# A state-space block on one core: TensorE's list, with the contraction directly behind the pair of broadcasts and the output products at other steps

### What does this kernel compute?

```python
xr, gate = jnp.split(x @ W_in.T, 2, axis=-1)
xr = xr + t_emb[:, None, :]
xc = silu(causal_depthwise_conv(xr, W_conv, taps=4) + b_conv)
mu, var = xc.mean(-1), xc.var(-1)
xn = (xc - mu) / jnp.sqrt(var + 1e-05) * ln_g + ln_b
Bm, Cm, dt = jnp.split(xn @ W_xproj.T, 3, axis=-1)
dt = jnp.tanh(dt @ W_dt.T + b_dt) * 0.01
Ad = 1.0 + dt * (-jnp.tanh(A_log))
Bd = Bm * jnp.minimum(norm(xn), 1.0)
def step(h, (ad, bd, xt, ct)):            # 1024 steps in sequence
    h = jnp.clip(h * ad[:, :, None] + bd[:, :, None] * xt[:, None, :], -10.0, 10.0)
    return h, jnp.einsum('bd,bdh->bh', ct, h)
y = ys + D * xn
out = x + y * silu(gate) @ W_out.T
```

### What was edited?

The contraction moves from the steps with `t % 4 == 1` to those with `t % 4 == 0`, where the pair stands too; it comes directly behind the pair. Four entries of the tables change: the fourth part of XR1 stands at step 19 and not 18, and the fourth and the seventh output product at 14 and 21 and not at 15 and 20. At step 11 the transposes of `to_channels` stand ahead of the output product. At one step the list has the order of the code: pair, contraction, transposes, input quad XR0, output product, XR1, second `to_channels`, gates.

```diff
-XR0_AT, XR1_AT, OUT_AT = (5, 6, 7, 8), (14, 15, 16, 18), (10, 11, 12, 15, 18, 19, 20, 22)
+XR0_AT, XR1_AT, OUT_AT = (5, 6, 7, 8), (14, 15, 16, 19), (10, 11, 12, 14, 18, 19, 21, 22)
 GATE0_AT, GATE1_AT = (23, 24, 26, 27), (28, 30, 31, 31)
...
                             bring_pair(k + 1, np_, 0)
-                    if t == 1 and back:
+                    if t == 0 and back:
                         contract(k - 1, SLOTS - 1)
-                    if t % 4 == 1 and t > 1 and scan:
+                    if t % 4 == 0 and t > 0 and scan:
                         contract(k, t // 4 - 1)
                     if t == 1 and front2a:
                         to_tokens(k, 0)
...
+                    if t == 11 and front2b:
+                        to_channels(k, np_, 0)
                     if t in OUT_AT and back:
                         out_part(k - 1, OUT_AT.index(t))
-                    if t == 11 and front2b:
-                        to_channels(k, np_, 0)
                     if t == 17 and front2b:
                         select(k, np_)
```

### What did one profiled run look like?

The page is one execution under the profiler, slowest core; times in us unless marked ns, Lnnn a source line. Parts: engine busy times, 40 slices in busy tenths (PEclk is TensorE's granted clock), DMA queues, the critical chain, the costliest instruction groups (busy, mean ns, idle before and its releaser), DMA issues.

```text
span 1551.2 us, 31051 instructions
## 1 busy us (share of the span) xinstructions
PE 1456.5 (94%) x9824; PEld 887.2 (57%) x9824; DVE 1371.9 (88%) x2492; ACT 978.9 (63%) x2471; POOL 910.9 (59%) x793
## 2 busy tenths in 40 slices
PE   4568999999999999999999999999999999998884
PEld 4455665655556656555566665555665665554431
DVE  3218999999999999999999999999999999999993
ACT  3566666676776676766766766667667666675200
POOL 2235766666667666666677666666776666666211
PEclk8679999999999999999999999999999999999886
DMA  5113333333333333333333333233333333333300
GB/s 193 44 40 71 66 68 83 70 69 68 72 78 70 74 82 69 70 68 70 78 74 71 82 73 69 67 68 83 67 73 82 75 67 68 69 76 73 74 15 20
DMA packets 159936, 110.46 MB, mean 71 GB/s; under 512 B 74864, under 2 KB 142704, under 8 KB 159744
## 3 DMA queue, kind: packets, MB, share of 16 engines
q1 hardware_dynamic: 159872, 109.73, 31.9%
HBM read 32.10 MB, written 8.39 MB: 26 GB/s over the span
## 4 chain that ended last, share of the span: by engine, by line
DVE 81%; issue 9%; PE 5%; ACT 3%; POOL 1%; DMA 0%; SPq 0%; POOLq 0%; DVEq 0%; ACTq 0%
DVE w L889 43%; DVE g L894 34%; PE b_bank L338 2%; ACT taps L617 2%; DVE u L813 1%; PE o_ps L415 1%; DVE var L783 0%; DMA w_in_s<-w_in_d 0%; PE o_ps L526 0%; PE xb L363 0%; PE y_ps L378 0%; DVE bcd_part L799 0%; DVE var L787 0%; ACT xc L607 0%; DVE u_parts L819 0%
## 5 line engine op out<-in xcount | busy, mean ns | idle before, releaser
L889 DVE SCALAR_TENSOR_TENSOR w<-g,par,xb 128x512 f32<-128x512 f32 x1024 | 765.2, 747 | 50.0 <-PE xb L363 13.9
L894 DVE TENSOR_SCALAR g<-w 128x512 f32<-128x512 f32 x1024 | 551.2, 538 | 25.8
L338 PEld LDWEIGHTS b_bank<-x_t,w_in_s 128*128 128x128 f32 x2048 | 258.9, 198 | 89.2 <-issue 76.8
L617 ACT ACTIVATE taps<-b_bank,vec_s 128x128 f32<-128x128 f32 x1024 | 271.2, 413 | 48.2 <-PE b_bank L338 48.2
L338 PE MATMUL b_bank<-x_t,w_in_s 128*128 128x128 f32 x2048 | 285.2, 288 | 15.4 <-ACT taps L617 10.9
L378 PE MATMUL y_ps<-g,cw 128*32 128x512 f32 x2048 | 278.3, 616 | 5.3 <-DVE g L894 5.2
L401 PE MATMUL o_ps<-w_out_s,yg 128*128 128x512 f32 x512 | 276.3, 635 | 3.4 <-POOL yg L927 3.4
L221 POOL TENSOR_TENSOR cv<-taps 128x512 f32<-128x512 f32 x61 | 73.4, 1204 | 314.4 <-ACT xc L607 297.5
L363 PE MATMUL xb<-xs,uw 64*128 64x512 bf16 x1024 | 225.5, 437 | 19.5 <-DVE w L889 18.9
L363 PEld LDWEIGHTS xb<-xs,uw 64*128 64x128 bf16 x1024 | 73.1, 139 | 212.4 <-DVE w L889 101.4
L224 POOL TENSOR_TENSOR cv<-cv,taps 128x512 f32<-128x512 f32 x122 | 152.8, 1252 | 9.6
(11 more groups left out here) (105 smaller groups left out, 1650.4 us busy)
## 6 DMA issues: line engine op xcount, KB each, us to landing
xs<-parts SPq DMA_DIRECT2D x512, 128.0 KB
x_in<-x_d SPq DMA_DIRECT2D x32, 256.0 KB
x_gin<-x_d SPq DMA_DIRECT2D x32, 256.0 KB
uw<-u_turned SPq DMA_DIRECT2D x512, 4.0 KB
x_res<-x_d SPq DMA_DIRECT2D x32, 256.0 KB
out_d<-o_sb SPq DMA_DIRECT2D x32, 256.0 KB
w_in_s<-w_in_d SPq DMA_DIRECT2D x4, 512.0 KB, 7.5
w_in_s<-w_in_d SPq DMA_DIRECT2D x1, 2048.0 KB, 10.9
```

The source lines that it names most:

```text
L338: mm = pe.matmul(bank[:, TOK * s:TOK * s + TOK], w_in_s[:, c, col0 + chan(jh):col0 + chan(jh) + P], src[:, c, :], start=(c == 0), stop=(c ...
L617: last = act.activation(taps[quad][:, d, tap, :, HIST:HIST + T], b_bank[:, TOK * d:TOK * d + TOK].rearrange("p (b t) -> p b t", b=B), ACT. ...
L889: dve.scalar_tensor_tensor(out=w[:, :], in0=g[:, (t - 1) % RING, :], scalar=par[kp][:, 0, t:t + 1], in1=xb[t % XB][:, :], op0=ALU.mult, op ...
L894: dve.tensor_scalar(g[:, t % RING, :], w[:, :], LIM, -LIM, ALU.min, ALU.max).then_inc(clipped, 1)
```

### How fast was the old version?

| what | value |
|---|---|
| time, median of 3 runs | 1550.6 us (1549.4 to 1550.76) |
| profiled execution: its own time, its span | 1553.02 us, 1551.2 us |
| TensorE (PE) busy | 1456.5 us, 94% |
| VectorE (DVE) busy | 1371.9 us, 88% |
| ScalarE (ACT) busy | 978.9 us, 63% |
| GpSimd (POOL) busy | 910.9 us, 59% |
| chain that ended last | DVE 81%, issue 9%, PE 5%, ACT 3%, POOL 1% |
| line 889, `w`, x1024 | 765.2 us, 747 ns each; idle before it 50.0 us, of that 13.9 us ended by `xb` of line 363 |
| line 894, `g`, x1024 | 551.2 us, 538 ns each; idle before it 25.8 us |
| line 401, output products, x512 | 276.3 us, idle before them 3.4 us |
| line 378, contraction, x2048 | 278.3 us, idle before it 5.3 us |

### Faster or slower?

Change in run time: +1.5%.

| | before | after |
|---|---|---|
| time, median of 4 runs | 1550.68 us (1549.4 to 1554.33) | 1575.2 us (1573.51 to 1576.58) |
| span of the profiled execution | 1551.2 us | 1574.8 us |
| mean period of a chunk (20 chunks, between VectorE's `var` of line 783) | 44.21 us | 45.02 us |

The changed kernel is slower: ratio 1.0154, 95% interval 1.0134 to 1.0174. The period grew by 0.81 us; 28 chunks of that are 23 us, nearly all of the difference of the spans (23.6 us).

A forecast was written before the change was run, and what follows sets the result against it. The prediction took VectorE's recurrence as the chain that ended last, with TensorE just ahead and hardly idle. A wait of 0.8 us in 28 chunks adds 22 us to the time before, giving 1573 us, range 1558 to 1580 us.

The forecast's parts named there:

- The delay ahead of GATE0: Ahead of GATE0's first part: XR1's last part ends 0.9 us later, so GATE0 starts near 728.25, not 727.35, TensorE idle.
- What it does to VectorE: At VectorE's read of the pair behind GATE0: waits 0.7 to 0.9 us per chunk, 28 x 0.8 = 22 us.
- some 0.1 us of slack: Between the end of the pair behind GATE0 and VectorE's read, 0.24 us apart: some 0.1 us absorbs delay.
- The contractions and the first tap products: Contractions find steps already clipped, so 1 us sooner costs nothing; ScalarE's later wait of over 2 us absorbs late tap products.
- TensorE's sum: TensorE's work per chunk: only order inside each stretch of two steps changes, so it stays within some 0.1 us.
- the strongest way to the other side: TensorE's new neighbours save over 1 us per chunk, covering the wait: about 1545 us; faster by over 0.2%, chance 0.07.
- VectorE's recurrence: Whole chunk before the change: the chain that ended last, with TensorE just ahead and hardly an idle moment.

### Why was the prediction right, and where it was loose?

The prediction said: the change is slower, 1573 us, because XR1's last part would end 0.9 us later, the tap products and `d_xn` of ScalarE with it, GATE0 behind them, and the pair behind GATE0, at a step where VectorE had almost no slack. Measured were 1575.2 us, a ratio of 1.0154 (1.0134 to 1.0174).

**The main cause.** The fourth part of XR1 (a group of TensorE's input projection) moved from between the output products of steps 18 and 19 to behind both. ScalarE must turn it into tap products and then write `d_xn` before TensorE may begin GATE0, the gate projection, in the same bank that `d_xn` empties. So TensorE stood idle ahead of GATE0 for 1.26 us of every chunk, before for 0.25 us. From the start of XR1's last part to the start of GATE0 it is 6.43 us before (720.92 to 727.35) and 6.42 us after (731.83 to 738.25): this loop has a fixed length as long as TensorE's own work fits into it (6.18 us before, 5.16 us after). Whatever stands ahead of XR1's last part instead of behind it is thus paid as idle time, here one output product. With this one number changed alone the kernel took 1575.23 us, and with it alone put back 1551.55 us.

**The delay ahead of GATE0.** Said: 0.9 us of new idle time. ScalarE's wait for XR1 grew from 1.04 to 1.94 us, just that. TensorE's stall grew by 1.01 us (0.25 to 1.26 us). With the late XR1 part alone it grew by 0.84 us, and with all the other moves alone by 0.15 us: that is work which the new order saved inside the loop and which was then waited away.

**What it does to VectorE.** Said: 0.7 to 0.9 us of waiting per chunk, 28 times 0.8 us, 22 us in all, since TensorE has nothing to give back later. VectorE waited 0.72 us at step 26, the period grew by 0.81 us, and the span by 23.6 us. The rest of the 0.81 us, some 0.1 us, is in VectorE's clips, which took 550 ns in the mean of 20 chunks, before 546 ns. Here the size is in part luck. The forecast took some 0.1 us of slack of VectorE off a delay of 0.9 us; that slack was there (the pair's end lay 0.24 us ahead of VectorE's read before, 0.11 us after). But since TensorE set the pace, as told below, the period grew by the stall of 1.01 us less the 0.20 us of TensorE's time that the new order saved. With XR1's last part alone late, stall and period both grew by 0.84 us. When GATE0's first two parts were put one step later, with XR1 as late as in the change, TensorE had the pair and a contraction to do meanwhile, and the kernel took 1551.18 us. This shows that the loss came through the stall ahead of the gate. That it reached VectorE by the pair queued behind the gate is seen in the trace (the 0.72 us), but this run does not tell it from a stall that lengthens a TensorE list which sets the pace anyway. Of the late tap products themselves a smaller cost stayed: 0.41 us of waiting at the next chunk's first transposes, not foreseen there.

**The contractions and the first tap products.** Said: neither costs. With XR1 put back, all the rest of the change was within the measurement (ratio 0.9997, 0.9988 to 1.0006). ScalarE waited 0.61 us for the late first tap products, and its later wait ahead of its `th` shrank from 2.75 to 1.94 us and so took that up, as forecast. Said of the contractions: their steps are clipped one to two microseconds earlier. In a chunk from the middle of the trace they started 2.3 to 3.6 us after the clip's end before, and still 1.05 us or more after it in the changed kernel.

**The loose step: TensorE's sum.** Said: the order inside a stretch changes its sum by some 0.1 us at most, and savings over 1 us would be needed to turn the result. The new order needs 0.2 us less per chunk (43.96 to 43.76 us). It could hardly show: with XR1 where it was, 0.15 us of it turned into a longer stall (0.25 to 0.40 us). With XR1's last part ahead of both products, the old order took 1544.87 us and the new one 1539.37 us. So the strongest way to the other side, that new neighbours save TensorE's time, was real in kind and one fifth of the size needed.

**What set the pace before.** The prediction had VectorE's recurrence as the chain that ended last, with TensorE just ahead. That is how the chain of waits reads, and it is not what set the pace. A kernel in the old order with XR1's last part earlier, which touches nothing of VectorE's, took 0.28 us less per chunk (43.93 us) and had TensorE busy for all of it; so the 44.21 us before were TensorE's 43.96 us of work and its 0.25 us of stall. If VectorE's list had set 43.93 us there, the new order with XR1's last part as early would have had that period too, unless its clips had become shorter by chance; it had 43.74 us, just what TensorE's work comes to. VectorE's busy time followed: 42.28 us of a chunk before, 42.02 us with XR1's last part first, 41.84 us in the new order with the same. Those 0.26 and 0.18 us are nearly the differences of the periods (0.28 and 0.19 us), and they are in the clips of line 894: over 20 chunks from the middle of each trace the mean clip took 546, 538 and 532 ns, 32 of them in a chunk; line 889 stayed at 747 ns. What stretches a clip is seen in the kernel before, VectorE first and GpSimd below:

```profile
703.62 1.31 DVE L894 TENSOR_SCALAR g<-w 128x512 f32<-128x512 f32 x1
```

```profile
703.37 1.27 POOL L919 TENSOR_TENSOR y_sum<-y_sum,d_xn 128x512 f32<-128x512 f32 x1 [2.94 <-ACT y_sum L584]
```

In this kernel the 349 clips with no GpSimd operation beside them took 0.41 to 0.43 us, the 675 others 0.60 us in the mean. The clip shown lasted until 704.93, past the end of GpSimd's operation at 704.64. The Trainium skill, GPSIMD Engine Reference, section Specifications, says that GpSimd's SBUF interfaces are shared with VectorE, with contention for VectorE's instructions in a two-port mode or with two SBUF inputs. The trace agrees so far: the clip reads and writes SBUF alone and took 0.88 us longer than the 0.43 us of one alone. It has one SBUF input, so only the two-port mode could apply, and no run here shows in which mode it ran. GpSimd's list hangs on ScalarE's and TensorE's, so a VectorE that runs ahead or behind meets it elsewhere: the longest clip of a chunk took some 1.3 us in the kernel before, some 1.05 us with XR1's last part first, and some 0.9 us in the new order with the same. That this is how VectorE settles at TensorE's period without a visible wait is argued from these sums and not shown by a run of its own.

### What carries over to other kernels?

When several engines run one list each, look for loops that leave an engine and come back to it (TensorE's part, ScalarE's work on it, TensorE's next use of the bank), and compare the loop's fixed length with the work placed inside it: a producer's last piece goes as early as it can, and whatever has no reader in a hurry goes behind it. A move of one piece by one slot can cost more than all the savings beside it (0.84 us of a chunk against 0.2 us here), and a stall ahead of a group also delays the short urgent operation queued behind the group. Before an order is judged neutral, the nearest stall must be looked at, since it swallows any saving made inside its loop.

### What did the runs show that was not expected?

- A chain of waits that is nearly all one engine does not prove that this engine sets the pace. The page gave VectorE 81% of the kernel before, and 80% and 82% of the two kernels with no stall at all, in whose chunks TensorE was busy for 43.93 of 43.93 us and 43.75 of 43.75 us.
- The order of the same matmuls is worth some 0.2 us of TensorE's time per chunk: 43.95 us against 43.75 us, with three kernels in each order that agree to 0.03 us.
- TensorE's busy share hides a stall of up to 0.17 us behind a float32 product, since the recorded end overlaps the next start by that much: the 0.25 us of the kernel before left only 0.08 us of it visible in a chunk's busy time (44.12 of 44.20 us). The Trainium skill, Perfetto Trace Analysis, section Identifying the Most-Contended Engine, warns that for TensorE the matmul busy share is not a good measure of how close a kernel is to its roofline, because pipelined instructions look smaller in the trace. The share misled here too, but the other way, since it counted part of a stall as busy; start-to-start times between the same two groups told what it did not.
